# Expert output biases gathered per token by GpSimd in place of dense gates, in an attention and mixture-of-experts kernel on one core

**Profiler page.** How to read it: one execution, slowest core, us unless ns; L and a number is a source line. 1 busy time by engine, 2 the same in 40 slices (tenths; PEclk the granted TensorE clock), 3 DMA queues, 4 the chain that set the end, 5 groups by cost and what they waited for, 6 DMA issues and landing times.

```text
span 1135.6 us, 22605 instructions
## 1 busy us (share of the span) xinstructions
PE 1096.4 (97%) x7029; PEld 790.1 (70%) x7029; DVE 866.5 (76%) x2705; ACT 873.3 (77%) x2024; POOL 312.1 (27%) x354
## 2 busy tenths in 40 slices
PE   6989999999899999999999999999999999999998
PEld 3666666777689967666677767776777776677765
DVE  6798887777645588877877787777777777778774
ACT  4776777788756688777888778887888778887885
POOL 4210067775011166770600042002400070002000
PEclk7999999999999999999999999999999999999999
DMA  6790012223257722110200010001100020000000
GB/s 207 242 409 37 1 47 81 71 73 143 84 163 220 201 60 56 50 49 6 68 10 1 1 54 25 1 2 30 48 1 1 21 58 1 1 1 22 1 1 10
DMA packets 67715, 72.71 MB, mean 64 GB/s; under 512 B 6482, under 2 KB 55409, under 8 KB 67473
## 3 DMA queue, kind: packets, MB, share of 16 engines
q1 hardware_dynamic: 38000, 37.68, 10.4%
q0 software_dynamic: 8224, 19.41, 5.7%
q10 hardware_dynamic: 21376, 14.21, 4.0%
HBM read 41.34 MB, written 29.93 MB: 63 GB/s over the span
## 4 chain that ended last, share of the span: by engine, by line
PE 85%; DVE 7%; issue 4%; DMA 2%; ACT 2%; DVEq 0%; ACTq 0%; SPq 0%
PE bank L1165 20%; PE bank L1145 18%; PE bank L1236 9%; PE bank L1235 9%; PE bank L1176 5%; PE bank L1059 4%; PE bank L1061 4%; PE bank L1060 4%; PE bank L1314 3%; PE bank L1152 2%; PE bank L1322 2%; DVE ctxT L533 2%; PE bank L1305 1%; PE bank L1175 1%; DVE arena L689 1%
## 5 line engine op out<-in xcount | busy, mean ns | idle before, releaser
L892 ACT ACTIVATE arena<-arena,zmin 128x512 f32<-128x512 f32 x512 | 371.4, 725 | 134.3 <-DVE zmin L689 129.5
L689 DVE CUSTOM_DVE_ANT_0 arena<-bank,strip 128x512 f32<-128x512 f32 x512 | 351.1, 688 | 114.6 <-issue 104.2
L867 ACT COPY arena<-bank 128x512 f32<-128x512 f32 x512 | 294.3, 576 | 63.9 <-PE bank L1145 60.5
L1145 PEld LDWEIGHTS bank<-mirror,arena 128*128 128x128 f32 x2048 | 241.8, 140 | 112.2 <-issue 34.3
L1145 PE MATMUL bank<-mirror,arena 128*128 128x128 f32 x2048 | 314.5, 276 | 5.2 <-ACT arena L867 5.1
L1165 PE MATMUL bank<-arena 128*64 128x256 f32 x2048 | 249.1, 385 | 1.8 <-DVE arena L556 1.8
L1235 PE MATMUL bank<-keys,q_high 128*128 128x512 f32 x512 | 247.8, 484 | 1.2 <-DVE zmin L689 1.1
L1165 PEld LDWEIGHTS bank<-arena 128*64 128x64 f32 x2048 | 136.0, 136 | 103.8 <-issue 44.8
L1236 PE MATMUL bank<-keys,q_low 128*128 128x512 f32 x512 | 203.0, 396 | 0.0
L461 POOL TENSOR_TENSOR xin_rest<-xr,xin_rest 128x512 f32<-128x512 f32 x8 | 10.3, 1282 | 410.0 <-DVE o L549 410.0
L1235 PEld LDWEIGHTS bank<-keys,q_high 128*128 128x128 f32 x512 | 97.1, 190 | 25.0 <-issue 16.2
(11 more groups left out here) (186 smaller groups left out, 1344.9 us busy)
## 6 DMA issues: line engine op xcount, KB each, us to landing
expert_slots<-picked SPq DMA_DIRECT2D x16, 512.0 KB, 12.7
picked<-expert_slots SPq DMA_DIRECT2D x32, 256.0 KB, 3.2
expert_outputs<-arena ACTq DMA_DIRECT2D x32, 256.0 KB, 3.6
strip<-bias_by_position SPq DMA_DIRECT2D x16, 448.0 KB, 6.0
xr<-normalised POOLq DMA_DIRECT2D x12, 256.0 KB, 3.4
arena<-in_expert_rows_dram ACTq DMA_DIRECT2D x1, 2698.5 KB, 11.2
arena<-_attn_hidden_states_dram SPq DMA_DIRECT2D x8, 256.0 KB, 5.2
normalised<-arena SPq DMA_DIRECT2D x2, 1024.0 KB, 6.7
```

The lines of the kernel that those rows point to most:

```text
L689: w.tensor_tensor_reduce(out=probs[:, m % RING, :], in0=score_bank[m % 2][:, :], in1=strip[:, u, (QT - 1 - qt) * P:(QT - 1 - qt) * P + S], ...
L867: a_.copy(pT[:, half % 2, a, :, m % 2 * P:(m % 2 + 1) * P], turn_bank[m % 2][:, :].rearrange("p (k q) -> p k q", k=QT)).then_inc(pT_ready, 1)
L892: a_.activation(tile, tile, ACT.Exp, bias=zmin[:, k:k + 1], scale=-1.0, accum_out=psums[:, parity, qt, a:a + 1]).then_inc(exped, 1)
L1145: last = T.transpose(turn_bank[m % 2][:, kt * P:(kt + 1) * P], probs[:, m % RING, kt * P:(kt + 1) * P], mirror[:, :])
```

**Timings so far.**

- median of 3 runs: 1138.38 us (1135.88 to 1140.77)
- profiled execution: 1137.31 us, its span 1135.6 us
- TensorE (PE) busy: 1096.4 us, 97%
- ScalarE (ACT) busy: 873.3 us, 77%
- VectorE (DVE) busy: 866.5 us, 76%
- GpSimd (POOL) busy: 312.1 us, 27%
- GpSimd's indirect DMAs that gather expert rows: 96, 971 ns each
- one group of the expert phase, 349.8 to 352.5 us: TensorE 4 transposes 0.60 us, 8 matmuls 1.13 us, 8 matmuls 1.06 us; VectorE 3 weight copies 0.70 us, output copy 0.68 us, then 1.08 us of "issue"
- chain that ended last: PE 85%, DVE 7%, issue 4%, DMA 2%, ACT 2%

**Task.**

```python
xn = layernorm(x)
# attention
q, k, v = xn @ Wq, xn @ Wk, xn @ Wv                      # 16 heads of 64
probs = softmax(q @ k.T / 8 + position_bias)             # per head, 512 x 512
attn = (probs @ v) @ Wo
# mixture of experts
shared = gelu(xn @ ws1 + bs1) @ ws2 + bs2
aff = softmax(xn @ Wr + br)                              # 31 experts
vals, idx = top_k(aff, 3)
gates = sum(one_hot(idx, 31) * vals[..., None], -2)      # dense, 31 per token
for e in range(31):
    routed += gates[..., e, None] * (gelu(xn @ We1[e] + Be1[e]) @ We2[e] + Be2[e])
out = x + attn + shared + routed + xn
```

**Patch.** The dense gates go: no product with the choices, no division, no transposes, no copies, no store and reload, no product with `Be2`. Instead the indices of the three chosen experts are kept, and `combine` gathers for each of a sequence's 4 x 3 blocks the rows of `Be2` by indirect DMA as it gathers the expert rows, adds them on GpSimd and then scales. Two pieces of VectorE's work go to GpSimd: the three products that pick a token's place (sequence 0, from pair 3 on), and one of the three weight copies of each expert group, so that each engine copies two. `combine` runs in the order 0, 2, 1, 3, 4, 5, 6, 7, is unrolled, and its sums for sequences 2 on wait until the last query casts of their sequence are done (`q_ready`). The ranking steps on VectorE move a little within their pairs.

```diff
+BY_DVE_TILES = 2
...
-        GATES_AT = {(0, 1): 0, **{(hp, 7): hp for hp in range(1, 7)}, (7, 1): 7}
-        assert sorted(GATES_AT.values()) == list(range(B))
+        SUMMED_AT = ((3, 6), (4, 4), (4, 6))
+        COMBINED = (0, EARLY, 1, *range(EARLY + 1, B))
+        assert sorted(COMBINED) == list(range(B)) and EARLY == 2
...
-        mixers = ((wo[:, :, :], Wo.rearrange("(h p) d -> p h d", p=P)), (be2_sb[:, :], Be2))
+        mixers = ((wo[:, :, :], Wo.rearrange("(h p) d -> p h d", p=P)),)
...
-            store_gates(0, 1)
+            sp.wait_ge(choices_kept, 1)
             load_sums(0)
             load_tokens(2)
-            store_gates(1, B)
...
+            pool.wait_ge(ranks_read, 2)
+            pool.wait_ge(q_ready, cnt(2 * (3 + 2)))
+            for k in range(TOP):
+                pool.wait_ge(places_summed, k)
+                g.tensor_tensor(work, is_choice[k], place, ALU.mult).then_inc(places_picked, 1)
...
-                e = pool.value_load(expert_of[0:1, n * GROUP + GROUP - 1:(n + 1) * GROUP], min_val=0, max_val=E - 1)
-                g.tensor_copy(we[:, n % W_RING, GROUP - 1, :], experts[:, bass.ds(e, 1), :].rearrange("p a w -> p (a w)")).then_inc(last_we_ready, 1)
+                for t in range(BY_DVE_TILES, GROUP):
+                    e = pool.value_load(expert_of[0:1, n * GROUP + t:n * GROUP + t + 1], min_val=0, max_val=E - 1)
+                    last = g.tensor_copy(we[:, n % W_RING, t, :], experts[:, bass.ds(e, 1), :].rearrange("p a w -> p (a w)"))
+                last.then_inc(last_we_ready, 1)
             for s in range(YE_RING):
                 pool.wait_ge(ye_stored[s], dma(len(range(s, GROUPS, YE_RING))))
 
...
+            def combine(j, i, added):
+
+                early = i < EARLY
+                of = slice(i * QT, (i + 1) * QT)
+                pool.wait_ge(rest_ready, cnt(j))
                 cleared()
+                pool.dma_start(xr[:, :, :], xn_dram[of].rearrange("t p d -> p t d")).then_inc(x_reloaded, 16)
+                pool.dma_start(xin[:, :, :], x[i].rearrange("(t p) d -> p t d", p=P)).then_inc(x_reloaded, 16)
+                g.tensor_copy(slot_b[:, :, :], slot_of[:, of, :]).then_inc(picks_copied, 1)
+                g.tensor_copy(expert_b[:, :, :], choice_of[:, of, :]).then_inc(picks_copied, 1)
+                g.tensor_copy(gate_b[:, :, :], gate_of[:, of, :]).then_inc(picks_copied, 1)
+                pool.wait_ge(picks_copied, cnt(3 * (j + 1)))
                 cleared()
                 for t in range(QT):
                     for k in range(TOP):
                         g.indirect_dma_start(out=picked[:, t, k, :], out_offset=None, in_=expert_dram[:, :],
                                              in_offset=bass.IndirectOffsetOnAxis(ap=slot_b[:, t, k:k + 1], axis=0)).then_inc(picks_loaded, 16)
+                if j == 0:
+                    pool.wait_ge(we_ready, cnt(GROUPS))
+                    pool.wait_ge(last_we_ready, cnt(GROUPS))
+                for t in range(QT):
+                    for k in range(TOP):
+                        g.indirect_dma_start(out=biases[:, t, k, :], out_offset=None, in_=Be2[:, :],
+                                             in_offset=bass.IndirectOffsetOnAxis(ap=expert_b[:, t, k:k + 1], axis=0)).then_inc(biases_loaded, 16)
+                pool.wait_ge(x_reloaded, 16 * 2 * (j + 1))
+                if j and COMBINED[j - 1] < EARLY:
+                    pool.wait_ge(early_stored, 16 * len([c for c in COMBINED[:j] if c < EARLY]))
+                if j and COMBINED[j - 1] >= EARLY:
+                    pool.wait_ge(o_ready, cnt(COMBINED[j - 1] + 1))
+                if i >= EARLY:
+                    pool.wait_ge(q_ready, cnt(2 * (HP * i + 8)))
                 g.tensor_tensor(rest[:, :, :], xr[:, :, :], xin[:, :, :], ALU.add).then_inc(rest_added, 1)
+                pool.wait_ge(picks_loaded, 16 * QT * TOP * (j + 1))
+                pool.wait_ge(biases_loaded, 16 * QT * TOP * (j + 1))
+                g.tensor_tensor(picked[:, :, :, :], picked[:, :, :, :], biases, ALU.add).then_inc(picks_biased, 1)
+                pool.wait_ge(picks_biased, j + 1)
                 g.tensor_tensor(picked[:, :, :, :], picked[:, :, :, :], gate_b[:, :, :].unsqueeze(3).broadcast_to([P, QT, TOP, D]),
                                 ALU.mult).then_inc(picks_scaled, 1)
+                pool.wait_ge(picks_scaled, cnt(j + 1))
                 for k in range(TOP):
+                    added += 1
+                    pool.wait_ge(rest_added, cnt(added))
                     g.tensor_tensor(rest[:, :, :], rest[:, :, :], picked[:, :, k, :], ALU.add)\
                         .then_inc(rest_ready if k == TOP - 1 and not early else rest_added, 1)
                 if early:
+                    added += 1
+                    pool.wait_ge(rest_added, cnt(added))
+                    g.tensor_tensor(rest[:, :, :], rest[:, :, :], held[:, i, :, :], ALU.add).then_inc(rest_ready, 1)
+                    pool.wait_ge(rest_ready, cnt(j + 1))
+                    cleared()
+                    pool.dma_start(out[i].rearrange("(t p) d -> p t d", p=P), rest[:, :, :]).then_inc(early_stored, 16)
+                return added
+
+            added = 0
+            for j, i in enumerate(COMBINED):
+                added = combine(j, i, added)
+            pool.wait_ge(early_stored, 16 * EARLY)
...
-                    dve.wait_ge(rest_ready, cnt(i + 1))
+                    dve.wait_ge(rest_ready, cnt(COMBINED.index(i) + 1))
...
-            def pick_places(k):
-                settle(w.tensor_tensor(work, is_choice[k], place, ALU.mult))
-
             def sum_places(k):
-                settle(w.tensor_reduce(slot_f[:, :, k], work, AX, ALU.add))
+                dve.wait_ge(places_picked, k + 1)
+                w.tensor_reduce(slot_f[:, :, k], work, AX, ALU.add).then_inc(places_summed, 1)
                 if k == TOP - 1:
+                    dve.wait_ge(places_summed, TOP)
                     w.tensor_copy(slot_of[:, :, :], slot_f[:, :, :]).then_inc(routed, 1)
 
             def map_tiles():
@@ -637,17 +652,12 @@
                 settle(w.reciprocal(f["rden"][:, :], f["denom"][:, :]))
                 settle(w.tensor_tensor(gate_of[:, :, :], gate_of[:, :, :], f["rden"][:, :].unsqueeze(2).broadcast_to([P, NT, TOP]), ALU.mult))
 
-            def keep_chosen():
-                settle(w.tensor_tensor(logits, logits, chosen, ALU.mult))
-
-            def divide_gates():
-                w.tensor_tensor(logits, logits, f["rden"][:, :].unsqueeze(2).broadcast_to([P, NT, E]), ALU.mult).then_inc(dense_ready, 1)
-
             def route(hp, k):
 
-                if (hp, k) in ((0, 6), (1, 4)):
+                if (hp, k) in ((0, 3), (1, 4)):
                     find_top(B - TOP_LATE + hp)
                 if (hp, k) == (1, 6):
+                    w.tensor_copy(choice_of[:, :, :], top8_at[:, :, 0:TOP]).then_inc(choices_kept, 1)
                     shift_logits()
                 if (hp, k) == (2, 1):
                     tally_tiles()
@@ -659,20 +669,14 @@
                     first_tiles((4, 8, 16))
                 if (hp, k) in ((3, 0), (3, 1)):
                     read_ranks(k)
-                if hp in (3, 4, 5) and k == 4:
-                    pick_places(hp - 3)
-                if hp in (3, 4, 5) and k == 6:
-                    sum_places(hp - 3)
-                if (hp, k) == (6, 0):
+                if (hp, k) in SUMMED_AT:
+                    sum_places(SUMMED_AT.index((hp, k)))
+                if (hp, k) == (3, 4):
+                    sum_exps()
+                if (hp, k) == (6, 2):
                     map_tiles()
-                if (hp, k) == (6, 4):
-                    sum_exps()
-                if (hp, k) == (6, 6):
-                    keep_chosen()
                 if (hp, k) == (7, 0):
                     read_map()
-                if (hp, k) == (7, 4):
-                    divide_gates()
...
-                    if begins and m in (4, 7):
-                        double_queries(1, 1, m // 7)
+                    if begins and m in (4, 6):
+                        double_queries(1, 1, m // 6)
...
-                _, numbers = nc.values_load_multi_w_load_instructions(expert_of[0:1, g * GROUP:(g + 1) * GROUP - 1], engines=[mybir.EngineType.DVE], min_val=0, max_val=E - 1)
+                _, numbers = nc.values_load_multi_w_load_instructions(expert_of[0:1, g * GROUP:g * GROUP + BY_DVE_TILES], engines=[mybir.EngineType.DVE], min_val=0, max_val=E - 1)
...
-            def copy_gates(c):
-                act.wait_ge(gates_turned, c + 1)
-                if c >= 2:
-                    act.wait_ge(gates_stored[c % 2], 16 * (c // 2))
-                a_.copy(gates_pro[c % 2], proj_bank[1][0:E, :]).then_inc(gates_copied, 1)
...
-                if hp == (HP - 3 if i == B - 1 else HP - 1):
-                    pe.wait_ge(gates_loaded, dma(i + 1))
-                    T.matmul(att_bank[:, :], be2_sb[:, :], gatesT[:, :], start=False, stop=False)
...
```

(47 more changed lines are left out.)

**Effect.** Faster: a run takes 2.3% less time than it did.

The changed kernel takes 1111.33 us, the median of 4 runs (1110.34 to 1112.93), against 1137.13 us before (1135.43 to 1140.77, 4 runs): a ratio of 0.977, 95% interval 0.9742 to 0.9799. The profiled executions have spans of 1135.6 and 1108.5 us, 27.1 us apart.

What follows compares the result with a forecast made beforehand. TensorE was taken to bound the kernel where the change acts. Gains of 7 (products), 4.5 (transposes), 3 (VectorE) and 2 (weight copies) less 1.5 (contention) made 15 us, giving 1123.5 us, range 1114 to 1135.

Steps and rivals of the forecast that it cites:

- The products: Dense gates' products on TensorE: two instructions of about 0.6 us, some 0.9 us in all; removing eight gains about 7 us.
- The transposes: The 32 gate transposes on TensorE in sequence 1: removing them gains 4 to 5 us, 4.5 in the sum.
- The weight copies: Expert phase: one copy less on VectorE per group can give back at most 4 us; 2 us counted.
- Contention: GpSimd's added work contending with VectorE: a loss of perhaps 1 to 2 us, 1.5 in the sum.
- The feared serial run: Expert phase: GpSimd's fetches and copies in series, 2.9 us a group for 2.4, cost 16 us; chance of slower 0.06.
- VectorE's share under sequence 0: VectorE loses three place products of 1.19 us and two gate passes of that width: about 6 us, 3 on the path.
- GpSimd's time: 96 more indirect DMAs and eight more passes of about 2.8 us: combine grows 14 us to some 38, ending in time.

**Why the prediction was right in direction and too small.**

**Main cause.** Less work and less waiting on TensorE, which bounds the kernel. The dense gates' way through TensorE is the largest part: the kernel before with it alone taken out ran in 1120.07 us against 1136.2 of the kernel before, measured beside it, so it gives 16.1 of the 25.8 us. Next come the even split of the weight copies (the changed kernel with three copies on VectorE and one on GpSimd took 1116.11 us, 4.8 us more) and the sums kept off the query casts (without the hold it took 1116.18 us, 4.9 us more). These parts were measured from different kernels, so they need not add up exactly. The forecast of 1123.5 us lay 12 us above the 1111.33 measured for three reasons, told below: the gates were priced at 11.5 us and gave 16.1, the weight copies at 2 and gave 4.8, and contention between GpSimd and VectorE was charged as a loss of 1.5 us where it became a gain of about 4.

**The products: right that TensorE is the limit, wrong size.** The step read "two instructions of about 0.6 us whose modelled ends overlap, some 0.9 us in all by my estimate". Their starts lie 0.53 us apart, the next product starts 1.02 us after the first of them, and a pair of heads with the product takes 16.67 us, without it 15.41: 1.25 us and not 0.9. With one such product put back in each sequence of the changed kernel the time was 1120.74 us, 9.4 us more than its 1111.33, where the step had 7. This is the gates' product of the kernel before, with the next product of the same bank behind it:

```profile
197.98 1.09 PE L1175 MATMUL bank<-gatesT,be_sb 31*128 31x512 f32 x2 [0.99 <-DMA gatesT<-gates_by_expert]
199.00 1.13 PE L1176 MATMUL bank<-ctxT,wo 128*128 128x512 f32 x2
```

The bracket shows a wait that the prediction left out: under sequence 1 the product stood for the reload of the gates. By the chain of waits of the kernel before, that was the end of a store of 4.5 us and a load of 5.5 us:

```profile
186.76 0.58 ACT picked L879
...
187.42 4.49 DMA gates_by_expert<-picked
...
192.31 5.54 DMA gatesT<-gates_by_expert
197.84 0.14 issue
197.98 1.09 PE bank L1175 x2
```

**The transposes: near in sum, wrong in mechanism.** The step counted 4 to 5 us of TensorE work, spread over sequence 1. Where four transposes stood at a pair's last tile (pairs 1 to 6) they cost about 0.1 us: with the gates taken out of the kernel before, pairs 2 to 5, which had nothing else to lose, became 0.11 us shorter, though TensorE is shown busy throughout them. In the two where they stood at the second tile (pairs 0 and 7) they cost 2.1 us, since the next key projection needs the same bank of TensorE's output memory and had to wait until ScalarE had copied the gates out. TensorE in pair 0 of sequence 1, before:

```profile
183.15 0.60 PE L1219 MATMUL bank<-ident,xin_rest 128*31 128x128 f32 x4
...
185.40 0.60 PE L1145 MATMUL bank<-mirror,arena 128*128 128x128 f32 x4
187.43 0.47 PE L1059 MATMUL bank<-xnT,wk 128*128 128x512 f32 x1 [1.43 <-issue]
```

The key projection (L1059) starts at 187.43 us, right after the gate copy (L879) ends at 187.34. In pair 7 it starts at 297.43 us, 0.10 us after that copy. Twice 2.1 and six times 0.11 make 4.9 us, most of it a wait and not work.

**The weight copies: right limit, wrong size.** The step allowed "at most 4 us" and counted 2. A group went from 2.38 to 2.22 us, about 5 us over 31 distances, and by its own trace the stage is 5.5 us shorter than with three copies on VectorE. The bound was short too: the 4.1 us in which the weight loads were idle were read in a window of 65 us, and scaled to the 74 us of 31 groups they are 4.7. Half was counted because both engines looked near their limit; but with three copies on VectorE these ended 0.10 us before the expert's first product began, so it was VectorE's loop that held TensorE. With two on each engine VectorE's copies still took 0.70 us, as the second ran under GpSimd's copy and took 0.49 us for 0.29; its loop was shorter by the fetch of one number alone. The feared serial run of two fetches and two copies on GpSimd did not come: its second copy starts 0.27 us after the first has ended.

**Contention: the sign was wrong.** The step charged 1 to 2 us for GpSimd's additional work, with no row behind the figure. It missed that the kernel before already paid for a collision, and that the hold (the sums wait for the last query casts of their sequence) takes it away. Without the hold, but with the new order, pair 6 of sequence 2 took 19.73 us, as long as before; what the order adds to the hold no run tells. VectorE of the kernel before in pair 6 of sequence 2, then GpSimd:

```profile
488.18 1.41 DVE L512 CAST q_high<-q_own 64x512 fp32r<-64x512 f32 x1
489.60 1.45 DVE L513 CAST q_high<-q_own 64x512 fp32r<-64x512 f32 x1
...
491.81 0.65 DVE L512 CAST q_high<-q_own 64x512 fp32r<-64x512 f32 x1
492.47 1.40 DVE L513 CAST q_high<-q_own 64x512 fp32r<-64x512 f32 x1
...
486.56 2.76 POOL L463 TENSOR_TENSOR picked<-picked,gate_b 128x1536 f32<-128x1536 f32 x1 [0.84 <-DMA picked<-expert_outputs,slot_b]
489.48 4.11 POOL L468 TENSOR_TENSOR xin_rest<-xin_rest,picked 128x512 f32<-128x512 f32 x3 [0.17 <-POOL picked L463]
```

Four casts take 4.9 us for 1.7, and the pair 19.33 us for 14.95. The first ends at 489.59 us, 0.28 us after the scaling pass under which it began, and each of the others 0.28 us after one of the sums: a cast that starts under such a pass ends only after it. With the changed kernel's sums moved onto these casts, in all six later sequences, it took 1143.85 us, 32.5 us more. The changed kernel has the casts and the sums one after the other (VectorE, then GpSimd, pair 6 of sequence 2):

```profile
474.15 0.42 DVE L528 CAST q_high<-q_own 64x512 fp32r<-64x512 f32 x1
474.58 0.42 DVE L529 CAST q_high<-q_own 64x512 fp32r<-64x512 f32 x1
...
475.19 1.28 POOL L474 TENSOR_TENSOR xin_rest<-xr,xin_rest 128x512 f32<-128x512 f32 x1 [9.31 <-DVE q_high L529]
```

Which passes are stretched fits the Trainium skill, "GPSIMD Engine Reference", section "Specifications": GpSimd shares its interfaces to SBUF, the on-chip memory, with VectorE, with contention where VectorE runs in a two-port mode or has two SBUF inputs. The traces agree as to the operands: the casts, with one source and both ends in SBUF, went from 0.42 to as much as 2.88 us, while passes that read a bank of TensorE's output, also those with a second operand in SBUF, stayed at 0.69 us. That the casts run in a two-port mode no trace shows.

**VectorE's share under sequence 0: smaller than counted.** Five passes of 1.19 us left it and 3 us were put on the path; sequence 0 became 1.4 us shorter, with TensorE's busy time in its window going from 113.4 to 115.8 of 120 us. With the gates taken off TensorE alone sequence 0 kept its length, so the 1.4 us come from elsewhere in the change; that it was these passes is likely but not shown, as no run put them back.

**GpSimd's time: enough, though undercounted.** A sequence's combine was to grow by 14 us to 38; it grew by 18, from 23 to 42. Each of the 96 bias gathers cost 959 ns and 0.3 us of "issue" before it, and the pass that adds the biases took 3.48 us, not 2.8. Its sums were done in time in every sequence all the same.

**The sum again.** Gates 16.1 us for the 11.5 counted, weight copies 4.8 for 2, the collision about 4 for minus 1.5 (4.4 us in its pair and 0.7 in the two before it, less 0.9 and 0.4 in two pairs, each under or right behind the sums of sequences 0 and 1, which no hold keeps off the casts), and sequence 0 1.4 for 3: 26.3 us for the 15 forecast, with 25.8 measured. About 1 us of the collision's gain is counted twice, as it came with the gates' removal too; so the terms hold to a microsecond or so, no closer.

**What to carry to other kernels.**

Before adding work to GpSimd, look whether VectorE's SBUF-to-SBUF passes vary in length: a cast with a median of 0.42 us and a maximum of 1.5 marks a collision, and moving the GpSimd passes can give time back. Whether it costs anything is read from the stage: in the changed kernel a copy of 0.43 us in pair 7 takes 1.45 to 1.48 us under the sums in sequences 2, 3, 5 and 6, and the pair keeps its 15.35 us. An engine shown busy all the time may still take four more short transposes for 0.1 us in one place and lose 2.1 us to them in another, because what counts is the bank that they hold until it is read. In a loop in which two engines look nearly full, find which one's last instruction ends just before the other's starts; taking work from that one gives back the other's idle time, here 0.16 us of each group of 2.38.

**What the runs showed of the hardware.**

In these traces a cast or copy of VectorE within SBUF and a pass of GpSimd over SBUF take turns: of some 300 that began under such a pass, in seven traces, all but one ended after it, and the one had begun 0.01 us behind the pass, which then took 1.56 us for 1.28. Casts of 0.42 us that began under one of the combine's passes took 0.64 to 2.88 us and ended 0.28 us after it, while that pass kept its length within 0.1 us (2.76 to 2.82 us for the scaling pass); a GpSimd pass of 1.28 us that began 0.01 us after a cast took 1.55 us, and the cast kept its 0.41. So the engine that comes second pays, and here that was mostly VectorE. VectorE's copy of 128x257 behaves alike, 0.49 us for 0.29 under GpSimd's copy of 0.40 us. A GpSimd pass with two full operands of 128x1536 takes 3.48 us, and one with a broadcast second operand 2.76. A product with only 31 of 128 partitions filled takes two instructions of 0.59 us or more, as one of 128 partitions does. The 96 additional indirect DMAs take 0.96 us of GpSimd's time each. In sequences 4 to 7 they run under pairs 0 and 1, which take 15.34 and 15.41 us, as in sequence 1, where none of them runs; a cast under one of them takes up to 0.67 us. Of the 1.6 us that the close and expert stage lost with the gates alone removed, the product accounts for 0.7; the granted clock of the kernel before was 0.50 (its level of 1.2 GHz) from 318 to 321 us, after TensorE had stood idle for 1.14 us, and 1.00 from 312 to 325 us in all the others. That may hold the rest, and no run tells it apart.
